# Attention maxima transposed at the end of their own step, PSUM banks dealt anew, and the output bias added by a bf16 matmul

**Profile.** One profiled execution on the slowest core, in us unless ns is written; L12 is line 12 of the kernel. 1 busy time (PEld: TensorE's weight loads), 2 busy tenths in 40 slices (PEclk: granted clock), 3 DMA queues, 4 the chain that ended last, 5 costly groups with the idle time before them and its releaser, 6 DMA issues.

```text
span 299.5 us, 8235 instructions
## 1 busy us (share of the span) xinstructions
PE 244.7 (82%) x2907; PEld 163.6 (55%) x2907; DVE 197.1 (66%) x663; ACT 167.4 (56%) x407; POOL 183.8 (61%) x254
## 2 busy tenths in 40 slices
PE   1748789799899999989999698863969999999750
PEld 1325547557557567566576475532423777778440
DVE  4676657779789898998889897743202655555420
ACT  5453767787877778779767455631204544446100
POOL 6625928629748978889799464284700155555851
PEclk9998979999999999999999799995687999999996
DMA  4652745915707517436244210192141144443210
GB/s 118 178 164 71 197 129 143 246 48 144 197 25 191 156 34 206 126 89 169 80 118 123 61 40 30 45 191 88 49 114 35 36 143 140 138 144 94 84 37 16
DMA packets 45673, 33.24 MB, mean 111 GB/s; under 512 B 9565, under 2 KB 42985, under 8 KB 45632
## 3 DMA queue, kind: packets, MB, share of 16 engines
q1 hardware_dynamic: 42944, 26.61, 33.0%
q0 software_dynamic: 2688, 6.10, 6.7%
HBM read 11.66 MB, written 8.52 MB: 67 GB/s over the span
## 4 chain that ended last, share of the span: by engine, by line
PE 52%; DVE 12%; issue 9%; ACT 8%; DMA 7%; SPq 6%; POOL 3%; POOLq 0%; ACTq 0%; DVEq 0%
PE X L627 9%; PE O L506 5%; DVE negm L840 5%; PE TS L611 5%; PE S L475 5%; PE M L539 5%; PE TS L490 3%; SPq L348 3%; ACT prob L696 3%; PE O L611 3%; PE M L611 3%; DMA qp<-mrow 2%; PE X L447 2%; PE X L434 2%; PE X L531 2%
## 5 line engine op out<-in xcount | busy, mean ns | idle before, releaser
L696 ACT ACTIVATE prob<-TS 128x512 f32<-128x512 f32 x128 | 72.2, 590 | 34.6 <-PE TS L490 34.0
L840 DVE TENSOR_REDUCE negm<-S 128x4 f32<-128x512 f32 x128 | 81.7, 680 | 9.2 <-PE S L475 8.6
L506 PE MATMUL O<-prob,vals 128*32 128x128 f32 x1024 | 42.1, 283 | 0.8 <-ACT oraw L705 0.8
L1330 POOL DMA_INDIRECT out_dram<-fin,tok x32 | 31.9, 998 | 13.1 <-issue 10.3
L1239 POOL DMA_INDIRECT rec_dram<-rec,slot x32 | 32.1, 1003 | 8.0 <-issue 5.7
L475 PE MATMUL S<-kp,qp 62*128 62x128 bf16 x512 | 31.9, 224 | 2.1 <-DVE negm L840 2.0
L506 PEld LDWEIGHTS O<-prob,vals 128*32 128x32 f32 x1024 | 24.6, 110 | 13.8 <-ACT prob L696 4.9
L490 PE MATMUL TS<-qp,kp 64*128 64x128 bf16 x512 | 28.5, 218 | 3.1 <-DMA qp<-mrow 2.3
L627 PE MATMUL X<-w2s,qp 128*128 128x128 f32 x240 | 28.2, 275 | 2.2 <-ACT qp L811 2.2
L627 PEld LDWEIGHTS X<-w2s,qp 128*128 128x128 f32 x240 | 27.4, 192 | 3.0 <-ACT qp L811 3.0
L811 ACT ACTIVATE qp<-TS,b_act 128x512 f32<-128x512 f32 x16 | 11.0, 686 | 29.2 <-PE TS L611 21.4
(11 more groups left out here) (173 smaller groups left out, 512.6 us busy)
## 6 DMA issues: line engine op xcount, KB each, us to landing
kp<-parts_k SPq DMA_DIRECT2D x48, 128.0 KB
qp<-parts_q SPq DMA_DIRECT2D x48, 128.0 KB
rec_dram<-zeros POOLq DMA_DIRECT2D x8, 264.0 KB
xe<-rec_dram SPq DMA_DIRECT2D x8, 264.0 KB
x_sb<-in_x_dram SPq DMA_DIRECT2D x8, 256.0 KB, 3.8
c_sb<-in_ctx_dram SPq DMA_DIRECT2D x8, 256.0 KB, 3.4
out_dram<-rec SPq DMA_DIRECT2D x8, 256.0 KB, 2.9
w1s<-in_L_ffn_W_dram SPq DMA_DIRECT2D x8, 256.0 KB
```

Of the source, the lines that this page charges most:

```text
L506: mm = nc.tensor.matmul(o_out[i * HV:(i + 1) * HV, u * L:(u + 1) * L], vals[G % 2][:, k, h, :], prob[n % 2][:, h * L:(h + 1) * L], start=( ...
L696: nc.scalar.activation(prob[n % 2][:, first:first + 4 * L], TS[:, a, :], ACT.Exp).then_inc(a_exp, 1)
L840: V.tensor_reduce(negm[n % 2][:, first:first + 4], S[:, a, :].rearrange("p (h k) -> p h k", k=L), AX.X, ALU.max, negate=True).then_inc(v_r ...
L1330: G_.indirect_dma_start(out_rows, bass.IndirectOffsetOnAxis(tok[p][:, t:t + 1], 0), fin[p][:, t, :], None, bounds_check=T - 1, oob_is_err= ...
```

**Timings so far.**

| what | us |
|---|---|
| median of 3 runs (lowest to highest) | 304.74 (301.19 to 306.84) |
| profiled execution, its own time | 301.35 |
| span of the profiled execution | 299.5 |
| busy in the span: TensorE matmuls (PE) | 244.7 (82%) |
| VectorE (DVE) | 197.1 (66%) |
| GpSimd (POOL) | 183.8 (61%) |
| ScalarE (ACT) | 167.4 (56%) |

**Computes.**

```python
def _layernorm(x, axis=-1, eps=1e-05):
    m = jnp.mean(x, axis=axis, keepdims=True)
    v = jnp.var(x, axis=axis, keepdims=True)
    return (x - m) / jnp.sqrt(v + eps)

# _L0_xattn_ref (query = layernorm(x), key = value = ctx_1024; HEADS = 16, HEAD_DIM = 8)
q = _slice_head(query, W_qkv, b_qkv, 0)
k = _slice_head(key, W_qkv, b_qkv, 1)
v = _slice_head(value, W_qkv, b_qkv, 2)
attn = jnp.einsum('bhnd,bhsd->bhns', q, k) * SCALE
attn = jax.nn.softmax(attn, axis=-1)
out = jnp.einsum('bhns,bhsd->bhnd', attn, v)
out = jnp.transpose(out, (0, 2, 1, 3)).reshape(query.shape[0], query.shape[1], DIM)
return out @ W_out + b_out

# the whole
x = x + jnp.tanh(g_xattn[0]) * _L0_xattn_ref(_layernorm(x, axis=-1), ctx_1024, ctx_1024, ...)
x = x + jnp.tanh(g_ffn[0]) * _L0_ffn_ref(_layernorm(x, axis=-1), ...)   # top-1 of 8 experts, 128 -> 512 -> 128
```

**Patch.** The transposition of the maxima of batch c moves from step c+1 to the very end of step c on TensorE; ScalarE copies them as the first thing of step c+1, and VectorE takes their lower part as the first thing of that step, ahead of the first maxima of the new batch. Of the values, the first half follows at once on the first shifted scores, the second half on the second. Bank M is left to the maxima and the transpositions back; `oT` goes to the bank of "at", and the projections of the queries go to the bank that the keys, values and logits use. The copy of O to `oraw` is made at the end of step n+3 instead of the start of step n+4. The heads are dealt to the two halves alternately (even and odd) so that the division is one operation instead of two. The output bias is split into three bf16 rows, which a matmul with rows of ones adds in the bank of "at" in front of the output projection; GpSimd's addition per group is gone. Some loads are issued one step earlier.

```diff
@@ x_tasks
-            bank0 = [("at", c - 5), second]
-            bank1 = [first, third]
-            bank2 = [("m", c - 1), ("back", c - 4), ("oT", c - 4)]
+            bank0 = [second] if c < 0 else [("at", c - 5), ("oT", c - 4)]
+            bank1 = [first, third] if c < 0 else [first, third, second]
+            bank2 = [("back", c - 4), ("m", c)]
...
-        oT_out = M[:, 0, 2 * L:3 * L]
+        oT_out = X[:, 0, 0:L]
+        AHEAD = 2
...
+        def q_bank(H):
+
+            return X[:, 0 if H < AHEAD else 1, :]
@@ TensorE, step
-                if is_batch(c - 1):
-                    bank_free(pe, "m", c - 1)
-                    pe.wait_ge(v_red, 4 * c)
-                    nc.tensor.transpose(m_out, negm[(c - 1) % 2][:], ident).then_inc(p_m, 1)
-                for t in at_q[0]:
-                    group_task(t[0], t[1])
-                if is_batch(c - 5):
-                    bank_free(pe, "at", c - 5)
-                    pe.wait_ge(a_oT, c - 4)
-                    nc.tensor.matmul(X[:, 0, 0:DE], onT[(c - 5) % 2][:], wout_g[:], start=True, stop=True).then_inc(p_at, 1)
                 if is_batch(c - 3):
                     values(c - 3, 0, 0)
                     values(c - 3, 0, 1)
...
+                if is_batch(c - 5):
+                    bank_free(pe, "at", c - 5)
+                    if c == 5:
+                        pe.wait_ge(s_brows, 16)
+                    nc.tensor.matmul(X[:, 0, 0:DE], ones_b[0:3, :], bout_rows[:], start=True, stop=False)
+                    pe.wait_ge(a_oT, c - 4)
+                    nc.tensor.matmul(X[:, 0, 0:DE], onT[(c - 5) % 2][:], wout_g[:], start=False, stop=True).then_inc(p_at, 1)
+                for t in at_q[0]:
+                    group_task(t[0], t[1])
                 if is_batch(c):
                     scores(c, 1)
                 if is_batch(c - 2):
                     shifted(c - 2, 1)
-                for t in at_q[2]:
-                    group_task(t[0], t[1])
                 if is_batch(c - 3):
                     values(c - 3, 1, 0)
                     values(c - 3, 1, 1)
+                for t in at_q[2]:
+                    group_task(t[0], t[1])
                 for t in at_q[3]:
                     group_task(t[0], t[1])
                 if is_batch(c - 4):
                     bank_free(pe, "oT", c - 4)
                     pe.wait_ge(v_on, c - 3)
                     nc.tensor.transpose(oT_out, on[(c - 4) % 2][:], ident).then_inc(p_oT, 1)
+                if is_batch(c):
+                    bank_free(pe, "m", c)
+                    pe.wait_ge(v_red, 4 * c + 4)
+                    nc.tensor.transpose(m_out, negm[c % 2][:], ident).then_inc(p_m, 1)
@@ ScalarE, step
-                if is_batch(c - 4):
-                    n = c - 4
-                    act.wait_ge(p_O, n + 1)
-                    if n >= 2:
-                        act.wait_ge(p_back, n - 1)
-                    nc.scalar.activation(oraw[n % 2][:], o_out, ACT.Copy).then_inc(a_O, 1)
-                if is_batch(c - 2):
-                    exps(c - 2, 0, 0)
                 if is_batch(c - 1):
                     n = c - 1
                     act.wait_ge(p_m, n + 1)
                     if n >= 2:
                         act.wait_ge(m_in[n % 2], 32 * (n // 2))
                     nc.scalar.activation(mrow[n % 2][:, 0, :], m_out, ACT.Copy).then_inc(a_m, 1)
+                if is_batch(c - 2):
+                    exps(c - 2, 0, 0)
...
                 if is_batch(c - 2):
                     exps(c - 2, 1, 0)
                     exps(c - 2, 1, 1)
+                if is_batch(c - 3):
+                    n = c - 3
+                    act.wait_ge(p_O, n + 1)
+                    if n >= 2:
+                        act.wait_ge(p_back, n - 1)
+                    nc.scalar.activation(oraw[n % 2][:], o_out, ACT.Copy).then_inc(a_O, 1)
@@ VectorE, normalise and step
-                for a in range(2):
-                    mm = V.tensor_tensor(on[n % 2][:, a * HALF:(a + 1) * HALF].rearrange("p (h d) -> p h d", d=HD),
-                                         o[:, a, :, 0:HD],
-                                         rl[:, a * HH:(a + 1) * HH].unsqueeze(2).broadcast_to([P, HH, HD]), ALU.mult)
-                mm.then_inc(v_on, 1)
+                V.tensor_tensor(on[n % 2][:].rearrange("p (h d) -> p h d", d=HD), o[:, :, 0:HD],
+                                rl[:].unsqueeze(2).broadcast_to([P, HEADS, HD]), ALU.mult).then_inc(v_on, 1)
...
+                if is_batch(c - 1):
+                    lower_part(c - 1)
                 if is_batch(c):
                     top(c, 0)
-                if is_batch(c - 1):
-                    lower_part(c - 1)
+                if is_batch(c - 4):
+                    normalise(c - 4)
                 if is_batch(c - 5):
                     residual(c - 5)
-                if is_batch(c - 4):
-                    normalise(c - 4, g - 2 if j == 0 and is_group(g - 2) else None)
@@ GpSimd, step
-                if j == 2 and is_group(g):
-                    H = g
-                    pool.wait_ge(a_xn, H + 1)
-                    pool.wait_ge(v_xl, H + 1)
-                    if H == 0:
-                        pool.wait_ge(v_wl, 1)
-                    rows = x_sb[:, H * GB:(H + 1) * GB, :]
-                    G_.tensor_tensor(rows, rows, bout_g[:].unsqueeze(1).broadcast_to([P, GB, DE]), ALU.add).then_inc(g_xb, 1)
+                if c == 2:
+                    pool.wait_ge(a_bp, 1)
+                    G_.tensor_tensor(bout_rest[:], bout_g[:], bout_p[:, 0, :], ALU.subtract).then_inc(g_brest, 1)
+                    pool.wait_ge(g_brest, 1)
+                    G_.tensor_tensor(bout_p[:, 1, :], bout_g[:], bout_p[:, 0, :], ALU.subtract).then_inc(g_brest, 1)
+                    pool.wait_ge(g_brest, 2)
+                    G_.tensor_tensor(bout_p[:, 2, :], bout_rest[:], bout_p[:, 1, :], ALU.subtract).then_inc(g_bp, 1)
```

More of the change, by code:

```diff
@@ L103, in flamingo_kernel @@
         mean_w = sb("mean_w", [P, P])
+        bout_p = sb("bout_p", [P, 3, DE], BF16)
+        bout_rest = sb("bout_rest", [P, DE])
+        bout_rows = sb("bout_rows", [3, DE], BF16)
         gains = sb("gains", [P, 2])
@@ L190, in flamingo_kernel @@
         v_seen0, g_seen = sem("v_seen0"), sem("g_seen")
+        a_bp, g_brest, g_bp, s_brows = sem("a_bp"), sem("g_brest"), sem("g_bp"), sem("s_brows")
         s_wg, g_mean, v_wgc, v_wT, v_wl, v_xl, g_sd, g_sub2, g_neg, g_nm, g_ldif = (sem("s_wg"), sem("g_mean"), sem("v_wgc"), sem("v_wT"), sem("v_wl"),
@@ L197, in flamingo_kernel @@
                                                                 sem("v_pos"), sem("v_place"), sem("v_slot"))
-        g_e1, g_rs1, g_e2, g_rs2, g_xb, q_split, k_split = (sem("g_e1"), sem("g_rs1"), sem("g_e2"), sem("g_rs2"), sem("g_xb"),
+        g_e1, g_rs1, g_e2, g_rs2, q_split, k_split = (sem("g_e1"), sem("g_rs1"), sem("g_e2"), sem("g_rs2"),
                                                            sem("q_split"), sem("k_split"))
@@ L301, in _ @@
                 for a in range(2):
-                    at = i * D + a * HALF
                     sp.dma_start(bqk[a * HALF:(a + 1) * HALF, i:i + 1],
-                                 b_qkv[at:at + HALF].rearrange("(h d o) -> d h o", d=HD, o=1),
+                                 b_qkv[i * D:(i + 1) * D].rearrange("(h a d o) -> a d h o", a=2, d=HD, o=1)[a],
                                  allow_slow_non_contiguous=True).then_inc(s_bias, 16)
@@ L351, in step @@
                 j, g = c % GB, c // GB
-                loads, stores = j == 0 and is_group(g + 2), j == 0 and is_group(g - 2)
+                loads, stores = j == 3 and is_group(g + 3), j == 3 and is_group(g - 2)
                 if is_batch(c - 1):
@@ L369, in step @@
                     sp.dma_start(out_v[:, sl, :], rec[(g - 2) % 3][:, :, 0:D]).then_inc(x1_out[(g - 2) % 3], 16)
[L370 to L373, removed]
+                if c == -6:
+                    sp.dma_start(c_sb[1][:], ctx_v[:, GB:2 * GB, :]).then_inc(c_in[1], 16)
+                if loads and g + 3 >= 2:
+                    sp.wait_ge(p_cT, g + 2)
+                    sp.dma_start(c_sb[(g + 3) % 2][:], ctx_v[:, bass.ds((g + 3) * GB, GB), :]).then_inc(c_in[(g + 3) % 2], 16)
                 if c == -8:
                     late_loads()
-                if j == 1 and 2 <= g + 3 < NG:
-                    rows = slice((g + 3) * GB, (g + 4) * GB)
-                    sp.dma_start(x_sb[:, rows, 0:D], x_v[:, rows, :]).then_inc(x_in[g + 3], 16)
+                if c == 3:
+                    sp.wait_ge(a_bp, 1)
+                    sp.wait_ge(g_bp, 1)
+                    sp.dma_start(bout_rows[:], bout_p[0:1, :, :]).then_inc(s_brows, 16)
+                if j == 3 and 2 <= g + 4 < NG:
+                    rows = slice((g + 4) * GB, (g + 5) * GB)
+                    sp.dma_start(x_sb[:, rows, 0:D], x_v[:, rows, :]).then_inc(x_in[g + 4], 16)
                 if c == B + 2:
@@ L427, in group_task @@
```

(43 more changed lines are left out.)

**After the run.** Change in run time: +3.9%.

The changed kernel took 318.73 us in the median of 10 runs (310.87 to 320.46), the kernel before 302.59 us (299.15 to 306.84). Some executions of either kernel, and most of the changed one's, run longer at a lower granted clock; taken over the others alone, the ratio is 1.039 (95% interval 1.031 to 1.048), 3.9% or about 12 us slower.

The account below looks back on a forecast made before the run. It took TensorE and VectorE as almost equally full, neither at a wall, the time between being mostly hand-overs through bank M. 12.4 + 3.5 - 5 - 3 - 3 = 5 us off 304.7, about 300 us; range 291 to 308.

Parts of the forecast that it names:

- this term: Bias matmul ahead of the output projection on TensorE: adds about 0.1 us 32 times, 3 us.
- at a wall: In the attention, of 45 us matmuls take 41.46 and VectorE 40.33; neither engine was held to be the limit.
- The waits on bank M: TensorE's waits for maxima read-out, `oT` read-out and the maxima's DMA: 8.9 us in 23 batches, at most 12.4 in 32.
- The round trip: VectorE's maxima, TensorE's transposition, ScalarE's copy, then VectorE's step: 0.6 us idle VectorE, uncovered in eight steps, 5 us.
- ScalarE's late copies: In the step where ScalarE makes the parts of queries and keys, VectorE waits longer for the maxima: 2 to 4 us.
- The forecast's other case: VectorE too full to cover 0.6 us in any of 32 steps: 19 us lost against 16 won, plus late copies; 311 us.
- The saving on VectorE: One wider division per batch, perhaps 0.25 us, instead of two taking 0.36 us: some 3.5 us over 32 batches.

**Why the prediction was wrong.**

It forecast about 300 us, a gain of about 5 us, with 291 to 308 us as its range; the changed kernel is 3.9% slower, about 12 us.

**The main cause is the output bias as a matmul on TensorE.** Put alone into the kernel before, it made that kernel 3.4% slower (1.027 to 1.041), 10 us; taken out of the changed kernel, it gave back 8 us (ratio 1.039 to 1.012). The forecast counted 0.1 us per step, 3 us in all, and had no row for such a product. The step that failed is the size of this term. Measured like for like, TensorE needs 0.59 us from the start of the bias product to the start of what follows the projection, where the projection alone needs 0.33 us: about 0.26 us per step, 8 us in 32 steps. Of this 0.16 us is the product itself; the other 0.10 us falls on the projection behind it, whose weights began to load 0.10 us or more ahead of its first matmul in most steps and now begin with it. Why the weights can't load earlier behind this product, no run shows.

The bias product is recorded with 228 ns, about as long as the 62-row product of the scores with almost as many columns (219 ns). The Trainium skill says the same of few rows in "TensorE: Matmul & The Clock Gate", section "Why this matters for your kernels": a single product with 32 contraction rows takes the time of one with 128. The trace agrees, with 228 ns for 3 rows against 219 ns for 62. But a product's own duration is not its price: five score products in a row span 0.47 us in all, so they start about 0.06 us apart, while TensorE went on only 0.16 us after the start of the bias product.

**TensorE was full, and the forecast said that it wasn't at a wall.** At full clock matmuls kept it 19.47 of 20.92 us in a group of four steps, so there were 1.45 us of idle time to take up new work, and most of the work added in each step came through to the time: with the bias product alone a group grew by 0.71 us of the roughly 1.0 us added. GpSimd's additions, which it replaced, were off the path: no run shows a gain from their leaving.

**The waits on bank M didn't go, they changed their name.** The forecast took 12.4 us as removable, most of it waits on that bank. In a group at full clock the transposition of the maxima waited 0.9 us before (most of it for ScalarE to read `oT` out of the bank) and waits 0.9 us after (for VectorE's last maxima); the transpositions back waited 0.4 us before and wait 1.4 us after, for the lower part of the maxima. Of the waits that it counted, only the one for the DMA of the maxima went, 1.5 us in the 120 us that it read. The failed step is that the bank was seen as the cause of the waits. A bank that is free earlier doesn't help where the transposition, at the end of the step, waits for data that VectorE has only then.

**The round trip was seen, but put on the wrong engine.** The forecast let VectorE idle 0.6 us in one step of four, 5 us, plus 2 to 4 us for ScalarE's late copies. In the profiled execution VectorE waited 23.5 us in all for ScalarE's copy. But with VectorE's order alone put back in the changed kernel, so that it did the first maxima instead of waiting, the kernel became 8.9% slower than the kernel before: the lower part came later, and TensorE waited for it 3.8 us per group instead of 1.1. The idle time of VectorE was slack; where the round trip costs time, TensorE pays it. With the bias back on GpSimd the kernel was still 1.2% slower than before (0.2 to 2.2%), and with the maxima and the order around them put back as well it took the time of the kernel before (ratio 0.996 to 1.004). So the new place of the maxima with the order around it costs some 3 to 4 us (between 1 and 7 by the interval), about half of the 8 us that the forecast had for the round trip, but the gain of 12.4 us that was to outweigh it isn't there.

The forecast's other case, a round trip that VectorE can't cover in any step, came to about 311 us, near the measured time; but it is right by luck, for it puts the loss on VectorE's idle time, which the run with VectorE's order put back shows to be slack.

**The saving on VectorE** was right in kind: one division of 0.29 us instead of two that together took 0.36 us. VectorE isn't the limit, so the 3.5 us that were counted for it never came.

What stays open: with the bias product alone, the steps in the middle of the attention grew by 0.17 us each, which would make 5.5 of the 10 us in 32 steps; the first seven steps alone lost 5.2 us in that trace, 2.2 us of it ahead of the first bias product, with stretches at half clock, and no run tells what brought that about. With the group's products early, taking the bias product out gave back only 1.1%. And which single move (the maxima, the projection behind the values, the order on VectorE) makes the last 1.2% was not tried.

**What to carry to other kernels.**

Before work is moved from an idle engine to a full one, price it by what it adds between the start of one neighbour and the start of the next on the full engine, not by its operations: here a matmul of three rows cost about 0.26 us in each of 32 steps, 0.10 us of it on its neighbour, and replaced additions off the path. A wait on a shared buffer is removable only if the data would be there earlier; look which event would come last if the buffer were free. And an engine's idle time ahead of an instruction says nothing of who pays: change that engine's order only after looking at who waits for its result.

**What the runs showed of the hardware.**

The projection's matmuls took longer where they stood behind the small bias product and added to what it had left in the bank. All matmuls of the projection, minimum/median/maximum in ns, in the kernel before and in the kernel before with the bias product alone:

```profile
L531 PE MATMUL X<-wout_g,onT x64: 279/279/567, 50.1 to 207.5; 128*128 128x136 f32 x64
```

```profile
L542 PE MATMUL X<-wout_g,onT x64: 279/383/597, 52.3 to 217.5; 128*128 128x136 f32 x64
```

The median rises from 279 to 383 ns. Ends of matmuls are modelled in these profiles, so the starts are the safer reading: the projection holds TensorE 0.43 us behind the product, against 0.32 to 0.33 us in three steps of four without it and 0.39 us in the fourth, where it stands right behind the transposition of the maxima (128.92 us) and its weights begin to load only 0.04 us ahead. So the head start of the weights goes with the time; whether adding to the bank costs anything of itself was not tried apart from it.

A product of three rows is recorded with as long a time as one of 62 (the bias product, and the scores in the group of the changed kernel):

```profile
L548 PE MATMUL X<-bout_rows,ones_b x32: 227/228/290, 53.4 to 223.4; 3*128 3x136 bf16 x32
```

```profile
L488 PE MATMUL S<-kp,qp 62*128 62x128 bf16 x64 | 3.5, 219 | 0.0
```

TensorE's clock fell late in the attention, while TensorE was far from idle. From the changed kernel's trace (stretch, length, busy time and count of PE, granted clock, DMA share, GB/s):

```profile
180.00:182.00 2.00, 1.45 (x9) 1.00 0.57 166
182.00:184.00 2.00, 1.60 (x29) 1.00 0.15 45
184.00:186.00 2.00, 1.78 (x30) 0.56 0.00 0
186.00:188.00 2.00, 2.00 (x21) 0.50 0.03 8
```

In the two stretches ahead matmuls kept TensorE 1.45 and 1.60 of 2 us; then the granted clock went from 1.00 to 0.50 of full speed (from 2.4 to 1.2 GHz) and stayed there until 197 us. The step that began at 185.36 us took 8.63 us, to 193.99 us, where steps of the group at full clock took 5.1 to 6.6 us.
